# Swapping two PSUM bank pairs and moving one evacuation ahead of the transposed chunks

## The edit

- In `conv1x1` the five tiles use the bank pairs the other way round: tiles k = 0, 2, 4 now use banks 0 and 1, and k = 1, 3 banks 2 and 3. The waits for the banks' other users are swapped with them: k = 0 waits for ScalarE's evacuation of tile 3's taps, k = 1 for the projection.
- The first row of an image is now made in banks 2 and 3.
- The projection waits for one evacuation fewer (count 5, not 6).
- ScalarE copies the border rows from the other buffer set ahead of the evacuation of k = 0, not behind it.
- ScalarE evacuates tile 3's taps (`d3_evac_of`) before the eight transposed chunks (`evac_transposed`), not behind them.

```diff
--- before.py
+++ after.py
@@ -701,8 +701,8 @@
                 nc.scalar.activation(p4[0:64, 0, 0, :], zt[0:64, 0:PW], ACT.Copy)
                 act.wait_ge(c1_ready, b * 81 + 1)
                 for t in range(NT):
-                    nc.scalar.activation(pbuf[:, 0, t, 1, 1:1 + W], ps[:, 0, t * W:t * W + W], ACT.Identity, bias=bias[:, t:t + 1])
-                nc.scalar.activation(p4[64:128, 0, 0, 1:1 + W], ps[64:128, 1, 0:W], ACT.Identity,
+                    nc.scalar.activation(pbuf[:, 0, t, 1, 1:1 + W], ps[:, 2, t * W:t * W + W], ACT.Identity, bias=bias[:, t:t + 1])
+                nc.scalar.activation(p4[64:128, 0, 0, 1:1 + W], ps[64:128, 3, 0:W], ACT.Identity,
                                      bias=bias[64:128, 4:5]).then_inc(evac_done, 1)
 
                 def step(j, s, first=False, last=False, normed=None):
@@ -712,9 +712,17 @@
                     ge(act, d3_ready, n16 - 1)
                     ge(act, t4_done, n16 - 1)
 
+                    if not first:
+                        act.wait_ge(evac_done, seq)
+                        nc.scalar.activation(pbuf[:, s, :, 0:2, :], pbuf[:, 1 - s, :, RB:RB + 2, :], ACT.Copy)
+                        nc.scalar.activation(p4[:, s, 0, :], p4[:, 1 - s, RB // 2, :], ACT.Copy)
+                    if last:
+
+                        nc.scalar.activation(pbuf[:, s, :, RB + 1, :], zt[:, :].rearrange("p (t w) -> p t w", w=PW), ACT.Copy)
+                        nc.scalar.activation(p4[64:128, s, RB // 2, :], zt[64:128, 0:PW], ACT.Copy)
                     rows = RB - 1 if last else RB
                     for k in range(5):
-                        cs = 1 - k % 2
+                        cs = k % 2
                         src = c1set(cs).rearrange("p a (r w) -> p (a r) w", w=W)
                         act.wait_ge(c1_ready, seq + k + 1)
                         if k == 0:
@@ -731,14 +739,6 @@
                             else:
                                 parity(1, 0, 2, 2)
                             parity(0, 0, 2, 2).then_inc(evac_done, 1)
-                            if not first:
-                                act.wait_ge(evac_done, seq)
-                                nc.scalar.activation(pbuf[:, s, :, 0:2, :], pbuf[:, 1 - s, :, RB:RB + 2, :], ACT.Copy)
-                                nc.scalar.activation(p4[:, s, 0, :], p4[:, 1 - s, RB // 2, :], ACT.Copy)
-                            if last:
-
-                                nc.scalar.activation(pbuf[:, s, :, RB + 1, :], zt[:, :].rearrange("p (t w) -> p t w", w=PW), ACT.Copy)
-                                nc.scalar.activation(p4[64:128, s, RB // 2, :], zt[64:128, 0:PW], ACT.Copy)
                         else:
                             t = k - 1
                             nc.scalar.activation(pbuf[:, s, t, 2:2 + rows, 1:1 + W], src[:, 0:rows, :], ACT.Identity,
@@ -759,25 +759,25 @@
                 step(0, 0, first=True)
                 if past:
                     squares(b - 1, HB - 1, 1)
+                d3_evac_of(b, 0, 0)
                 if past:
                     evac_transposed(b - 1, HB - 1, 1)
-                d3_evac_of(b, 0, 0)
                 step(0, 1, normed=b - 1 if past else None)
                 squares(b, 0, 0)
+                d3_evac_of(b, 0, 1)
                 if past:
                     attn_exp(b - 1)
                 evac_transposed(b, 0, 0)
-                d3_evac_of(b, 0, 1)
 
                 def slots_of(j):
                     step(j, 0)
                     squares(b, j - 1, 1)
+                    d3_evac_of(b, j, 0)
                     evac_transposed(b, j - 1, 1)
-                    d3_evac_of(b, j, 0)
                     step(j, 1)
                     squares(b, j, 0)
+                    d3_evac_of(b, j, 1)
                     evac_transposed(b, j, 0)
-                    d3_evac_of(b, j, 1)
 
                 middle(act, b, slots_of)
                 J = HB - 1
@@ -785,18 +785,18 @@
                 squares(b, J - 1, 1)
                 if y0:
                     group_sqrt(gy, gsy, b - 2)
+                d3_evac_of(b, J, 0)
                 evac_transposed(b, J - 1, 1)
-                d3_evac_of(b, J, 0)
                 if y0:
                     stats_out(b - 2)
                 step(J, 1, last=True)
                 squares(b, J, 0)
                 if has_next:
                     group_sqrt(gx, gs, b + 1)
+                d3_evac_of(b, J, 1)
                 if has_next:
                     bias_of(b + 1)
                 evac_transposed(b, J, 0)
-                d3_evac_of(b, J, 1)
 
             images(act, image)
             squares(NB - 1, HB - 1, 1)
@@ -977,9 +977,9 @@
             def first_row(b):
                 pe.wait_ge(row_loaded, b * 32 + 32)
                 ge(pe, evac_done, b * 81)
-                ge(pe, d3_evac, b * NBLK)
+                ge(pe, ya_done, b * NBLK - LAG)
                 for t in range(5):
-                    o = ps[:, 0, t * W:t * W + W] if t < NT else ps[:, 1, 0:W]
+                    o = ps[:, 2, t * W:t * W + W] if t < NT else ps[:, 3, 0:W]
                     mm(o, ws_a[:, t * 128:t * 128 + 128], xra[:, :], stop=False)
                     last = mm(o, ws_b[0:CB, t * 128:t * 128 + 128], xrb[:, :], start=False)
                 last.then_inc(c1_ready, 1)
@@ -1021,15 +1021,14 @@
                     pe.wait_ge(x_loaded[s], (b * HB + j) * 48 + 48)
                     for k in range(5):
                         t = 4 if k == 0 else k - 1
-                        cs = 1 - k % 2
+                        cs = k % 2
                         if k == 0:
                             ge(pe, evac_done, seq - 1 if isinstance(j, int) and j == 0 and s == 0 else seq)
-                            if y1:
-                                ge(pe, ya_done, n16 - LAG)
+                            ge(pe, d3_evac, n16)
                         else:
                             ge(pe, evac_done, seq + (k - 1))
-                        if k == 1:
-                            ge(pe, d3_evac, n16)
+                        if k == 1 and y1:
+                            ge(pe, ya_done, n16 - LAG)
 
                         def wide(first):
                             for h in range(2):
@@ -1048,12 +1047,12 @@
                             for h in range(2):
                                 for e in range(2):
                                     rows = xa[:, s, h * HALF:h * HALF + HALF].rearrange("p (r e w) -> p r e w", e=2, w=W)[:, :, e, :]
-                                    mm(ps[64 * e:64 * e + 64, 2 * cs + h, 0:q], ws_a[:, 512 + 64 * e:576 + 64 * e], rows, stop=False)
+                                    mm(ps[64 * e:64 * e + 64, h, 0:q], ws_a[:, 512 + 64 * e:576 + 64 * e], rows, stop=False)
                             for h in range(2):
                                 for e in range(2):
                                     r = slice(h * CB, h * CB + CB)
                                     rows = xb[r, s, :].rearrange("p (r e w) -> p r e w", e=2, w=W)[:, :, e, :]
-                                    last = mm(ps[64 * e:64 * e + 64, 2 * cs + h, 0:q], ws_b[r, 512 + 64 * e:576 + 64 * e], rows, start=False)
+                                    last = mm(ps[64 * e:64 * e + 64, h, 0:q], ws_b[r, 512 + 64 * e:576 + 64 * e], rows, start=False)
                         elif k % 2:
                             narrow(True)
                             last = wide(False)
@@ -1095,7 +1094,7 @@
                     if not y:
                         return
                     by, jy = (b - 2, HB - 1) if isinstance(j, int) and j == 0 else (b - 1, j - 1)
-                    pe.wait_ge(evac_done, b * 81 + j * 10 + (5 * s + 6))
+                    pe.wait_ge(evac_done, b * 81 + j * 10 + (5 * s + 5))
                     proj_sums(by, jy, s, *y_banks(s, False), b * NBLK + j * 2 + (s + 1))
 
                 conv1x1(0, 0)
```

## The computation

```python
def _L0_conv_ref(x, w_qkv, w_dw, w_proj, temperature):
    b, c, h, w = x.shape
    c_fix = c // HEADS
    qkv = jnp.einsum('oc,bchw->bohw', w_qkv, x)
    qkv = jax.lax.conv_general_dilated(qkv, w_dw, window_strides=(1, 1), padding=((1, 1), (1, 1)), dimension_numbers=('NCHW', 'OIHW', 'NCHW'), feature_group_count=3 * c)
    q, k, v = jnp.split(qkv, 3, axis=1)
    q = q.reshape(b, HEADS, c_fix, h * w)
    k = k.reshape(b, HEADS, c_fix, h * w)
    v = v.reshape(b, HEADS, c_fix, h * w)
    q = _f_normalize(_custom_normalize(q))
    k = _f_normalize(_custom_normalize(k))
    attn = jnp.einsum('bhcn,bhdn->bhcd', q, k) * temperature
    attn = jax.nn.softmax(attn, axis=-1)
    out = jnp.einsum('bhcd,bhdn->bhcn', attn, v)
    out = out.reshape(b, c, h, w)
    return jnp.einsum('oc,bchw->bohw', w_proj, out)

x = x + _L0_conv_ref(_gn(x), ...)
x = x + _L1_conv_ref(_gn(x), ...)
```

## Where the time went without the edit

| | |
|---|---|
| median of 3 runs | 9518.82 us (9516.22 to 9528.85) |
| the profiled execution's own time | 9516.22 us |
| its span | 9514.5 us |
| mean granted TensorE clock | 0.982 |
| busy in the span: TensorE, VectorE, ScalarE, GpSimd | 9139.2, 8670.6, 6592.7, 2206.4 us |
| from 700 to 4300 us (first layer) busy: TensorE, VectorE, ScalarE | 3546.37, 3218.36, 1785.49 us |
| from 5200 us on (second layer) busy: TensorE, VectorE, ScalarE | 4165.49, 4189.84, 4104.10 us |

### Its profile

How to read it: one execution, slowest core, us unless ns; L and a number is a source line. 1 busy time by engine, 2 the same in 40 slices (tenths; PEclk the granted TensorE clock), 3 DMA queues, 4 the chain that set the end, 5 groups by cost and what they waited for, 6 DMA issues and landing times. The chain is left out here.

```text
span 9514.5 us, 206328 instructions
## 1 busy us (share of the span) xinstructions
PE 9139.2 (96%) x69680; PEld 4207.9 (44%) x69680; DVE 8670.6 (91%) x8697; ACT 6592.7 (69%) x7136; POOL 2206.4 (23%) x3200
## 2 busy tenths in 40 slices
PE   6999999999999999999996599999999999999999
PEld 3444444444444444444442244444444444444444
DVE  7989989899899898998883799999999999999998
ACT  3555545454445454454550599999999999999998
POOL 0000000000000000000000155555555555555555
PEclk9999999999999999999997799999999999999999
DMA  3225656555555555564548355555555555555554
GB/s 112 69 69 158 172 148 171 162 157 162 160 159 161 158 161 158 161 172 139 151 139 303 71 126 126 126 127 125 127 125 126 127 125 127 124 128 127 125 126 107
DMA packets 706828, 1331.57 MB, mean 140 GB/s; under 512 B 129296, under 2 KB 424148, under 8 KB 706096
## 3 DMA queue, kind: packets, MB, share of 16 engines
q1 hardware_dynamic: 642800, 1220.63, 47.7%
q0 software_dynamic: 61632, 102.15, 3.9%
q10 hardware_dynamic: 1792, 0.01, 0.0%
HBM read 817.67 MB, written 504.57 MB: 139 GB/s over the span
## 5 line engine op out<-in xcount | busy, mean ns | idle before, releaser
L1386 DVE SCALAR_TENSOR_TENSOR acc<-pbuf,dwc,acc 128x1024 f32<-128x1024 f32 x3072 | 3718.6, 1278 | 504.8 <-ACT acc L750 500.4
L894 PE MATMUL ps<-t0b,w 64*64 64x456 f32 x10656 | 2240.0, 548 | 116.2 <-ACT t0b L826 109.8
L894 PE MATMUL ps<-zb,w 64*64 64x456 f32 x10656 | 2219.7, 542 | 3.0 <-issue 3.0
L894 PE MATMUL ps<-zb,w3h 64*64 64x456 f32 x10656 | 2217.4, 548 | 0.0
L894 PE MATMUL ps<-t2b,w3t 64*64 64x456 f32 x10656 | 2187.1, 542 | 0.0
L1631 DVE SCALAR_TENSOR_TENSOR zb<-xr,cur,ps 128x1368 f32<-128x1368 f32 x888 | 1452.2, 1635 | 43.3 <-PE ps L894 27.2
L1637 DVE SCALAR_TENSOR_TENSOR zb<-t1b,cur,zb 128x1368 f32<-128x1368 f32 x888 | 1455.1, 1639 | 2.5 <-ACT t1b L834 2.4
L894 PEld LDWEIGHTS ps<-t0b,w 64*64 64x64 f32 x10656 | 823.2, 133 | 1321.9 <-issue 1304.4
L826 ACT ACTIVATE t0b<-xr,cur 128x1368 f32<-128x1368 f32 x888 | 1346.3, 1516 | 72.4 <-POOL w3t L584 72.4
L894 PEld LDWEIGHTS ps<-zb,w 64*64 64x64 f32 x10656 | 920.4, 133 | 1046.5 <-issue 1024.1
L675 ACT ACTIVATE qkt<-ps 128x384 f32<-128x384 f32 x1024 | 489.8, 491 | 1184.7 <-PE ps L992 1184.1
(11 more groups left out here) (186 smaller groups left out, 10597.5 us busy)
## 6 DMA issues: line engine op xcount, KB each, us to landing
xr<-x_scratch SPq DMA_DIRECT2D x740, 342.0 KB, 4.8
x_scratch<-yxa SPq DMA_DIRECT2D x110, 1536.0 KB, 5.8
x_scratch<-yxb SPq DMA_DIRECT2D x220, 384.0 KB, 7.5
sxa<-in_x_dram SPq DMA_DIRECT2D x128, 512.0 KB, 5.7
v_scratch<-acc SPq DMA_DIRECT2D x512, 128.0 KB, 2.6
yxa<-in_x_dram SPq DMA_DIRECT2D x128, 512.0 KB, 6.5
va<-v_scratch SPq DMA_DIRECT2D x128, 512.0 KB, 7.4
xd<-x_scratch SPq DMA_DIRECT2D x740, 85.5 KB
```

Source lines behind the costliest of these rows:

```text
L894: return nc.tensor.matmul(o, l, r, start=start, stop=stop, **kw)
L1386: nc.vector.scalar_tensor_tensor(out=a, in0=pbuf[:, s, t, dy:dy + RB, dx:dx + W], scalar=dwc[:, t, TAPS[n]:TAPS[n] + 1], in1=a, op0=ALU.mu ...
```

## Forecast, written ahead of the run

TensorE was taken to bound the first layer, busy 3546 of 3600 us at the full clock. 120 blocks x 0.48 us = 58 us, less 7 us, made about 51 us more: 9570 us, range 9530 to 9596 us.

## Measured

The kernel now needs 0.62% more time.

| | before | after |
|---|---|---|
| median | 9518.63 us (9516.22 to 9528.85) | 9579.85 us (9574.92 to 9583.57) |
| ratio, with 95% interval | | 1.0062 (1.0044 to 1.008) |
| span of the profiled execution | 9514.5 us | 9574.4 us |
| TensorE idle, first gram product of a ring, typical | 0.33 us | 0.73 to 0.82 us |

The account below looks back on a forecast made before the run.

Parts of the forecast that it names:

- Where the delay comes from: Ahead of the first transposed chunk: ScalarE first does the 1.02 us evacuation, so the gram product starts near 2226.6, not 2226.13.
- No slack in the ring: Eight transposed chunks over two banks, with waits in each turn: nowhere in them is the 0.5 us won back.
- The strongest case for the other side: Eight chunks absorb the 0.5 us; earlier free banks win about 0.15 us in each of 120 blocks: 9500 us; faster 0.10.
- Nothing gained from bank pairs and border copies: Border copies fill idle ScalarE time, nothing comes sooner; swapped bank pairs free nothing, their wait being 2.0 us in 3500 us.
- The changes of image: Seven changes: the bias step hides the evacuation, the first row no longer waits for it; perhaps 1 us each, 7 us less.
- the main term: First layer, evacuation ahead of the transposed chunks: 120 blocks x 0.48 us = 58 us more.

## Looking back

### Why the prediction was right, with one term of its sum wrong

**The main cause.** The kernel became slower by 61 us chiefly because ScalarE now evacuates tile 3's taps (1.02 us) between the end of the taps and the first transposed chunk. TensorE, busy 98.5% of the first layer before the change, waits for that chunk before its first gram product. Its idle time there rose from 0.33 us to 0.73 to 0.82 us in a regular block. The distances from one block's bank 4 evacuation to the next show 42.8 us of the loss in the 96 regular blocks. The same move costs more in the second block of an image, where the softmax's exponential now also stands ahead of that chunk: with it put back those seven distances were 19 us shorter and the ratio was 1.0049, where the whole change has 1.0062. With this reordering alone, on otherwise unchanged code, the kernel took 9569.96 us against 9515.39 us, a ratio of 1.0057 (1.0041 to 1.0074), where the whole change has 1.0062.

**Where the delay comes from, right.** The prediction let the copy start about 0.2 us after the transposes and let about half a microsecond of it hide, so that 0.48 us a block would show. The copy started 0.15 us after the transposes. Measured in distances between blocks: +0.48 us inside a pass of the loop (two blocks), +0.41 us across its turn. With only half of the copy in front, ScalarE reached the first chunk 0.73 us after the transposes' start instead of 1.07 us, and the kernel took 9507.80 us, ratio 0.9991 (0.9982 to 1.0001). Its 96 regular distances grew by 3.4 us instead of 42.8 us; that the total came out no longer than before owes something to the lower clock around the changes of image, which lasted 48 us there and 92 us before. The Trainium skill ("Perfetto Trace Analysis", Optimizing Scalar/DVE Operations) advises to break up instructions of ScalarE that cause bubbles on other engines while ScalarE isn't saturated. The traces agree for this place: one copy of 1024 columns cost 0.48 us a block, its first half alone 0.05 us.

**No slack in the ring, right.** In the ring TensorE transposes a chunk, ScalarE copies it and TensorE multiplies it, over two banks. From the first gram product to the last the eight chunks take 4.46 us before and after. A second copy of the same size in front added 0.92 us to each regular distance, and 0.92 us is what two such copies in a row lie apart (2232.86 and 2233.78), so all of it showed; the kernel took 9729.01 us, ratio 1.0223 (1.0206 to 1.024). The strongest case for the other side, that the ring absorbs the delay, is ruled out by that.

**Nothing gained from bank pairs and border copies, right.** In the kernel before, the evacuation of banks 0 and 1 ended at 2232.12, before the second channel tile needed them at 2233.37, and the wait for it was 2.0 us in 3500 us; there was nothing to free. The swap without the new order even cost time. With the swapped banks and the old order the first channel tile waited 0.34 to 0.43 us for that evacuation, inside the loop's pass and at its turn, and the kernel took 9533.26 us, ratio 1.0015 (1.0005 to 1.0025). It costs so little because at the turn of the loop TensorE stood still for 0.34 us anyway: +23.4 us inside passes, +6.1 us at the turns.

**The changes of image, wrong.** The prediction took 7 us off, for seven image changes at which the bias step hides the evacuation and the first row no longer waits for it. It had no term for the softmax's exponential, and it took the clock as full, where the traces before and after show 92 us at the lower level, all around the changes of image. Around them the traces show +27.0 us over 31 distances, where its own figures (24 of the 120 blocks at 0.48 us, less 7 us) make about +5 us. The seven distances that hold the bias step and the next image's first row did fall, by 13.0 us in all. That the bias step hides the evacuation there is not shown by this: with the evacuation in its old place and the swapped banks they were 14.2 us shorter than before as well, and the lower clock took 61 us of them in the kernel before and 44 us in the changed one. The main miss is elsewhere. In the second block of an image ScalarE also does the softmax's exponential with a table load of 1.28 us. In the old order both were done 3.6 us before the transposes began. In the new order they stand behind the evacuation and ahead of the first chunk, TensorE waited 2.04 us, and these seven distances grew by 16.6 us. With the exponential put back ahead of the evacuation that wait was 0.38 us, that block's distance fell from 47.68 to 44.93 us in the mean, and the kernel took 9563.41 us, ratio 1.0049 (1.0032 to 1.0065). The rest of the difference around the changes of image (+12.3 us in that run) is partly the same 0.4 to 0.5 us a block and partly one long distance at the very end of the layer (45.44 us in the changed kernel, 38.43 us before), whose cause is open. The Trainium skill ("ScalarE: Activation LUTs", What ACT_TABLE_LOAD costs) gives about 1.28 us for the load, as the row shows. It adds about 1.38 us of drain to each switch. The rows show none of that here: the evacuation ended at 1977.06, the load began at 1977.08, and the exponential followed at 1978.37.

**Why the total still came within 10 us.** The regular blocks gave 42.8 us (48 at 0.48 us, 48 at 0.41 us) where the forecast has 46 us, the changes of image 27 us where it has 5 us, and what follows the last block was 9 us shorter in this profile. That last part varied between 4519 and 4530 us among the runs and is not an effect of the change that these runs could show. So the main term was right by its mechanism, and that the missing 22 us left the total so near was in part luck.

### What to carry to other kernels

An engine that is idle half of the time, as ScalarE is in this layer (1769 of 3600 us busy), can still set the pace: when a saturated engine waits for its answer in a ring of two buffers, work put ahead of that answer shows in full, less only what the first piece of the ring hides. Before a copy is moved forward, compare its length with that time (here 0.5 us against 1.02 us), move only as much as fits, and look at what else stands between it and the answer in rarer passes, a table load above all. And look for a need for the moved result: here the second channel tile wanted the freed banks only at 2233.37, 1.25 us after the copy had ended at 2232.12. Last, split a total by kind of block before you explain a few microseconds of it: here runs of nearly the same code spent 48 to 92 us of this layer at the lower clock.

### What was not expected

- With the bank pairs swapped and the evacuation left behind the chunks, the new wait cost 0.50 us inside a pass of the loop and in most images nothing at its turn, where TensorE already stood still for 0.34 us for "issue": typically 38.09 us without and 38.10 us with the wait. The same wait can be priced differently in two copies of the same code.
- After the long wait of 2.04 us in the changed kernel TensorE ran at a mean granted clock of 0.54 from 1979.2 to 1982.6 us, close to its lower level of 1.2 GHz; the three transposes of a chunk took 0.85 us there instead of 0.49 us. Where that wait was 0.38 us the clock stayed at 1.00 through the chunks:

```profile
1979.20:1982.60 3.40, 3.40 (x20) 3.40 (x21) 3.29 (x11) 1.26 (x3) 0.00 (x0) 0.54 0.83 238
```

```profile
1974.00:1980.00 6.00, 5.62 (x54) 4.96 (x50) 5.80 (x14) 4.16 (x8) 0.00 (x0) 1.00 0.47 121
```

(Busy times of the engines in the windows from 1979.2 to 1982.6 us of the changed kernel and from 1974 to 1980 us of the one with the exponential put back; the third number from the end is the granted clock.) So a wait at the change of image can be paid twice, as idle time and as slow chunks behind it. The ring took 5.95 us there (1979.16 to 1985.11) instead of 4.46 us, and moving one line took 1.66 us of wait and 1.49 us of slow chunks off this block, 3.15 us in all (48.23 to 45.08 us). Not each block gained as much: later in this block the clock fell once more in both kernels, and how many such stretches one of these distances holds differs. In the changed kernel they were typically 48.23 us with two stretches, 46.75 us with one and 45.17 us with none; with the exponential put back 45.07 us with one and 43.49 us with none. At an equal number of stretches the line is worth 1.7 us, and the mean of 2.75 us holds about 1 us of clock besides.
